# A four-layer graph network on one core: slots of 512 edge rows that hold one tile of nodes, against slots that hold two halves of one tile each

**Profile.** The page is one execution under the profiler, slowest core; times in us unless marked ns, Lnnn a source line. Parts: engine busy times, 40 slices in busy tenths (PEclk is TensorE's granted clock), DMA queues, the critical chain, the costliest instruction groups (busy, mean ns, idle before and its releaser), DMA issues. The chain is left out here.

```text
span 6235.4 us, 118391 instructions
## 1 busy us (share of the span) xinstructions
PE 5007.7 (80%) x27459; PEld 3675.1 (59%) x27459; DVE 4649.8 (75%) x14945; ACT 2859.5 (46%) x9291; POOL 4010.3 (64%) x3603
## 2 busy tenths in 40 slices
PE   2776666656999978888779999999999677788886
PEld 1544444433555565555558888888888555555555
DVE  4966666653888849999657877778777577589995
ACT  0021111115899843333347777777777322233332
POOL 0177777774777627777268888878888133277773
PEclk9999999999999979999879999999999766699998
DMA  5133333333555624444323333333333244244444
GB/s 204 35 92 94 97 95 93 92 83 92 131 132 135 122 71 111 112 113 111 70 74 81 83 83 84 85 81 85 84 83 85 53 121 122 79 110 113 111 112 79
DMA packets 561349, 607.37 MB, mean 97 GB/s; under 512 B 250982, under 2 KB 457606, under 8 KB 558966
## 3 DMA queue, kind: packets, MB, share of 16 engines
q0 software_dynamic: 160448, 249.58, 19.5%
q1 hardware_dynamic: 400822, 356.85, 19.0%
HBM read 416.70 MB, written 197.97 MB: 99 GB/s over the span
## 5 line engine op out<-in xcount | busy, mean ns | idle before, releaser
L647 POOL DMA_INDIRECT l_nodes<-table,l_pay x1536 | 1525.9, 993 | 744.7 <-issue 402.3
L735 PE MATMUL pair<-l_msg,l_hot 128*128 128x384 f32 (+1 forms) x3072 | 1202.7, 537 | 190.3 <-DVE l_msg L805 167.1
L671 ACT ACTIVATE l_scaled<-l_nodes,l_pay 128x160 f32<-128x160 f32 x2560 | 858.1, 415 | 910.3 <-DMA l_nodes<-table,l_pay 698.4
L1360 POOL DMA_INDIRECT att_there<-table2s,att_pay x512 | 820.0, 1602 | 285.6 <-issue 174.4
L735 PEld LDWEIGHTS pair<-l_msg,l_hot 128*128 128x128 f32 x3072 | 576.2, 198 | 619.8 <-issue 432.4
L1360 POOL DMA_INDIRECT att_here<-table2d,att_pay x512 | 560.6, 1095 | 156.1 <-issue 155.8
L442 PE MATMUL pair<-now,place_hot_t 26*128 26x128 f32 x1664 | 658.2, 497 | 0.0
L422 ACT ACTIVATE now<-pair 26x128 f32<-26x128 f32 x832 | 222.2, 267 | 889.7 <-PE pair L440 889.7
L523 POOL DMA_INDIRECT sorted_s<-place_pay,sorted_row x416 | 411.6, 990 | 310.8 <-issue 310.8
L523 POOL DMA_INDIRECT sorted_d<-place_pay,sorted_row x416 | 476.1, 1145 | 126.8 <-issue 126.8
L440 PE MATMUL pair<-place_lo,place_hi 128*26 128x128 bf16 x832 | 234.1, 281 | 330.3 <-DVE place_picked L479 272.2
(11 more groups left out here) (342 smaller groups left out, 12378.0 us busy)
## 6 DMA issues: line engine op xcount, KB each, us to landing
krow<-keyrow SPq DMA_DIRECT2D x104, 512.0 KB, 5.1
agg<-l_acc SPq DMA_DIRECT2D x256, 192.0 KB
value<-att_value SPq DMA_DIRECT2D x128, 320.0 KB, 2.5
sum_value<-value SPq DMA_DIRECT2D x128, 320.0 KB
agg<-l_acc SPq DMA_DIRECT2D x128, 240.0 KB
l_nodes<-table,l_pay POOLq DMA_INDIRECT x1536
sorted_s<-fill SPq DMA_DIRECT2D x8, 2208.0 KB
l_pay<-sorted_s SPq DMA_DIRECT2D x128, 138.0 KB
```

Source lines behind the costliest of these rows:

```text
L647: pool.indirect_dma_start(out=nodes[b][:, g, :], out_offset=None, in_=table, in_offset=bass.IndirectOffsetOnAxis(ap=pay[b][:, g, 1:2].bitc ...
L671: act.activation(scaled[j.mod(2)][:, g, i, :], nodes[b][:, g, :], ACT.Copy, scale=y).then_inc(scaled_made, 1)
L735: mm = pe.matmul(sum_ps[j.mod(2)], hot[j.mod(2)][:, g, :], msg[j.mod(2)][:, g, :], start=(g == 0), stop=(g == G - 1))
L1360: pool.indirect_dma_start(out=rows[:, g, :], out_offset=None, in_=table, in_offset=bass.IndirectOffsetOnAxis(ap=pay[j.mod(4)][:, g, at:at ...
```

**Timings so far.**

- median of 3 runs: 6238.39 us (6224.42 to 6240.1)
- profiled execution: 6237.28 us
- its span: 6235.4 us
- busy PE, PEld: 5007.7 us (80%), 3675.1 us (59%)
- busy DVE: 4649.8 us (75%)
- busy ACT: 2859.5 us (46%)
- busy POOL: 4010.3 us (64%)
- moved by DMA: 607.37 MB in 561349 packets

**Computes.**

```python
def layer0(s, v, edge_attr, edge_feature, W_fc1, W_fc2, src, dst):
    sh1 = SQRT3 * edge_attr / norm(edge_attr)
    w = relu(edge_feature @ W_fc1) @ W_fc2
    w0, w1, w2, w3, w4 = split(w, [64, 128, 160, 192])
    xs, xv = s[dst], v[dst]
    tp = concat(w0 * xs, w3 * (xv . sh1) / SQRT3, (w1 * xs)[:, :, None] * sh1[:, None, :],
                w2[:, :, None] * xv, w4[:, :, None] * cross(xv, sh1) / SQRT2)     # 480 numbers an edge
    agg = segment_sum(tp, src) / 32
    ...
def layer1_and_3(...):                  # silu in place of relu, no cross product: 384 numbers an edge
    agg = segment_sum(edge_feat, edge_dst)
def layer2(...):
    ex = exp(a - segment_max(a, dst)[dst])                                        # 4 heads
    den = segment_sum(ex, dst); agg = segment_sum(ex * h, dst)                    # 160 + 4 numbers an edge
```

**Change tried.** A tile's rows are now padded to half slots of 256 rows. A slot still has 512 rows, 4 a partition, but its two halves may belong to different tiles; 116 slots take the place of 128. In the edge layers and in the weighted sums the four matmuls of `back` form two groups of two, each with a PSUM bank of its own, and there are two carries, two running sums and two stores for each slot. In the edge layers the two carries of a slot are placed among the operations of the next slot's `product`. Loads of the edge layers and of the weighted sums put rows of both halves on each partition, so that each partition's row of a load is two pieces. The attention edges' loop is not edited, and runs over 116 slots.

```diff
@@ -25,8 +25,10 @@
 HI = NT + 1
 G = 4
 SLOT = P * G
-SLOTS = (E + NT * (SLOT - 1)) // SLOT
-SLOTS += SLOTS % 2
+HALF = SLOT // 2
+SLOTS = ((E + NT * (HALF - 1)) // HALF + 1) // 2
+SLOTS += -SLOTS % 4
+HALVES = 2 * SLOTS
 ROWS = SLOTS * SLOT
 WS, WD = 2 + 3 + 64, 2 + 4 + 8 + 16 + 2
 PAIRS = SLOTS // 2
@@ -220,25 +222,25 @@
         ends = [sb(f"tile_ends{k}", [HI, 1]) for k in range(2)]
         runsum = [sb(f"runsum{k}", [HI, P]) for k in range(2)]
         hist = [sb(f"hist{k}", [HI, P]) for k in range(2)]
-        nums = sb("slot_nums", [HI, SLOTS + 2])
-        nums_i = sb("slot_nums_i", [HI, SLOTS + 2], I32)
-        past = [sb(f"past{k}", [HI, SLOTS + 2]) for k in range(2)]
-        tile_of = [sb(f"tile_of{k}", [P, SLOTS + 2]) for k in range(2)]
-        big = sb("row_f", [P, SLOTS])
-        last = sb("last", [P, SLOTS])
+        nums = sb("slot_nums", [HI, HALVES + 2])
+        nums_i = sb("slot_nums_i", [HI, HALVES + 2], I32)
+        past = [sb(f"past{k}", [HI, HALVES + 2]) for k in range(2)]
+        tile_of = [sb(f"tile_of{k}", [P, HALVES + 2]) for k in range(2)]
...
@@ -290,12 +292,12 @@
                                               ALU.mult, ALU.add))
             st.wait(st.n)
             for k in range(2):
-                st.did(dve.tensor_scalar(cnt_i[k][:, :], cnt[k][:, :], float(SLOT - 1), None, ALU.add))
+                st.did(dve.tensor_scalar(cnt_i[k][:, :], cnt[k][:, :], float(HALF - 1), None, ALU.add))
 
                 st.did(dve.tensor_tensor(s.start[k][:, :], runsum[k][:, :], hist[k][:, :], ALU.subtract))
             st.wait(st.n)
             for k in range(2):
-                st.did(dve.tensor_scalar(slots_i[k][:, :], cnt_i[k][:, :], SLOT.bit_length() - 1, None,
+                st.did(dve.tensor_scalar(slots_i[k][:, :], cnt_i[k][:, :], HALF.bit_length() - 1, None,
                                          ALU.arith_shift_right))
             st.wait(st.n)
             for k in range(2):
...
@@ -586,7 +588,7 @@
         scaled = [sb(f"scaled{b}", [P, G, 3, D] if cross else [P, G, 1, D]) for b in range(2)]
         hot = [sb(f"hot{b}", [P, G, P]) for b in range(2)]
         msg = [sb(f"msg{b}", [P, G, fw]) for b in range(2)]
-        acc = [sb(f"acc{b}", [P, fw]) for b in range(2)]
+        acc = [sb(f"acc{b}", [P, fw]) for b in range(4)]
         at_in = [sb(f"attr_t{b}", [P, tw]) for b in range(2)]
         hid = [sb(f"hid{b}", [P, 2 * P]) for b in range(2)]
         bent = sb("bent", [P, 2 * P])
@@ -594,7 +596,7 @@
         sums2, sums3 = ([sb(f"{n}{b}", [P, G, CV]) for b in range(2)] for n in ("sum2", "dot"))
         w_xs = [sb(f"ws{b}", [P, G, CS]) for b in range(2)]
         pay_in, gathered = ([signal(f"{name}_{n}{b}") for b in range(4)] for n in ("pay_in", "gathered"))
-        stored = [signal(f"{name}_stored{b}") for b in range(2)]
+        stored = [signal(f"{name}_stored{b}") for b in range(4)]
         turned, at_copied, hid_made, bent_made, hid_copied, w_made, scaled_made, product_steps, summed, acc_made = (
             signal(f"{name}_{n}") for n in ("turned", "attr_copied", "hid_made", "bent_made", "hid_copied", "w_made",
                                             "scaled_made", "product_steps", "summed", "acc_made"))
@@ -605,25 +607,29 @@
         SCALED = 3 * G if cross else G
         w_ps = [s.pair[b][:, :].rearrange("p (g c) -> p g c", g=G) for b in range(2)]
         turn_ps, hid_ps = s.bank[4][0:CS, :] if cross else s.bank[4][:, 0:P], s.bank[5][:, 0:2 * P]
-        sum_ps = [s.bank[6 + b][:, 0:fw] for b in range(2)]
-        loads = rows.rearrange("(j p g) w -> j p (g w)", p=P, g=G)
-        stores = agg.rearrange("(j p) w -> j p w", p=P)
+        sum_ps = [s.bank[6 + h][:, 0:fw] for h in range(2)]
+        loads = rows.rearrange("(j h p g) w -> j p h (g w)", h=2, p=P, g=G // 2)
+        stores = agg.rearrange("(j h p) w -> j h p w", h=2, p=P)
         block = ctx.enter_context(nc.Block())
 
         def slot(x, eng, j):
             at = j.n if j.r is None else eng.snap(j.times(1))
-            return x[bass.ds(at, 1)].rearrange("a p f -> (a p) f")
+            return x[bass.ds(at, 1)]
 
         @block.sync
         def _(sp):
             def load(j):
                 b = j.mod(4)
                 past(sp, product_steps, j - 4, PRODUCT)
-                sp.dma_start(pay[b][:, :, :].rearrange("p g w -> p (g w)"), slot(loads, sp, j)).then_inc(pay_in[b], 16)
+                sp.dma_start(pay[b][:, :, :].rearrange("p (h g) w -> p h (g w)", h=2),
+                             slot(loads, sp, j).rearrange("a p h f -> (a p) h f")).then_inc(pay_in[b], 16)
 
             def store(j):
-                past(sp, acc_made, j)
-                sp.dma_start(slot(stores, sp, j), acc[j.mod(2)][:, :]).then_inc(stored[j.mod(2)], 16)
+                for h in range(2):
+                    past(sp, acc_made, j - 1, 2, h + 1)
+                    at = 2 * j.mod(2) + h
+                    sp.dma_start(slot(stores, sp, j)[:, h].rearrange("a p f -> (a p) f"), acc[at][:, :]
+                                 ).then_inc(stored[at], 16)
 
             def step(j):
                 if (j + 3).real():
@@ -632,7 +638,7 @@
                     store(j - 1)
 
             turns(sp, step, 3, 1)
-            for b in range(2):
+            for b in range(4):
                 sp.wait_ge(stored[b], 16 * (SLOTS // 2))
 
         @block.gpsimd
@@ -729,12 +735,13 @@
 
             def back(j):
                 past(pe, product_steps, j, PRODUCT)
-                past(pe, acc_made, j - 2)
+                past(pe, acc_made, j - 1, 2)
                 settle(pe, passed)
                 for g in range(G):
-                    mm = pe.matmul(sum_ps[j.mod(2)], hot[j.mod(2)][:, g, :], msg[j.mod(2)][:, g, :], start=(g == 0),
-                                   stop=(g == G - 1))
-                mm.then_inc(summed, 1)
+                    mm = pe.matmul(sum_ps[g // 2], hot[j.mod(2)][:, g, :], msg[j.mod(2)][:, g, :], start=(g % 2 == 0),
+                                   stop=(g % 2 == 1))
+                    if g % 2 == 1:
+                        mm.then_inc(summed, 1)
 
             def step(j):
                 if (j + 2).real():
@@ -758,7 +765,7 @@
                 vec = msg[h][:, :, 96:].rearrange("p g (i c) -> p g i c", i=3)
                 w = w_ps[h]
                 wide = lambda a: spread(a, 2, 3)
-                past(dve, summed, j - 2)
+                past(dve, summed, j - 2, 2)
                 dve.wait_ge(gathered[b], Turn(j.n // 4 * 4, j.r).times(16 * G // 4, 16 * G))
                 y = pay[b][:, :, y_at:y_at + 3]
                 xs, xv = nodes[b][:, :, 0:CS], nodes[b][:, :, CS:].rearrange("p g (i c) -> p g i c", i=3)
@@ -784,10 +791,14 @@
                     hots(0, G)
                     st.wait(at1)
                     at2 = st.did(dve.tensor_tensor(sum2[:, :, :], dots[:, :, 0], dots[:, :, 1], ALU.add))
+                if cross and (j - 1).real():
+                    carry(j - 1, 0)
                 past(dve, w_made, j, 2)
                 if cross:
                     st.wait(at_dot)
                     st.did(dve.tensor_tensor(msg[h][:, :, 0:CS], w[:, :, 0:CS], xs, ALU.mult))
+                    if (j - 1).real():
+                        carry(j - 1, 1)
                     st.did(dve.tensor_tensor(vec[:, :, :, 0:CS], wide(w[:, :, CS:2 * CS]), sc[:, :, :, 0:CS], ALU.mult))
                     st.did(dve.tensor_tensor(vec[:, :, :, CS:CS + CV], wide(w[:, :, 128:160]), xv, ALU.mult))
                     st.did(dve.tensor_tensor(vec[:, :, :, 96:128], wide(w[:, :, 192:224]), crossed[:, :, :, :], ALU.mult))
@@ -811,14 +826,14 @@
                 dve.scalar_tensor_tensor(hid[j.mod(2)][:, :], bent[:, :], 1.0, hid_ps, ALU.add, ALU.mult
                                          ).then_inc(hid_copied, 1)
 
-            def carry(j):
-                b = j.mod(2)
-                col = bass.ds(j.times(1), 1)
-                past(dve, summed, j)
+            def carry(j, h):
+                at = 2 * j.mod(2) + h
+                col = bass.ds(j.times(2, h), 1)
+                past(dve, summed, j - 1, 2, h + 1)
                 if (j - 2).real():
-                    dve.wait_ge(stored[b], Turn((j.n - b) // 2 * 2, j.r).times(8))
-                past(dve, acc_made, j - 1)
-                dve.scalar_tensor_tensor(acc[b][:, :], acc[1 - b][:, :], s.keep[k][:, col], sum_ps[b],
+                    dve.wait_ge(stored[at], Turn(j.n - j.mod(2), j.r).times(8))
+                past(dve, acc_made, j - 1, 2, h)
+                dve.scalar_tensor_tensor(acc[at][:, :], acc[(at + 3) % 4][:, :], s.keep[k][:, col], sum_ps[h],
                                          ALU.mult, ALU.add).then_inc(acc_made, 1)
 
             def step(j):
@@ -826,10 +841,11 @@
                     bend(j + 1)
                 if j.real():
                     product(j)
-                if (j - 1).real():
-                    carry(j - 1)
-
-            dve.memset(acc[1][:, :], 0.0).then_inc(zeroed, 1)
```

(110 more changed lines are left out.)

**Outcome.** Run time went down by 2.3%.

The changed kernel took 6089.61 us (median of 4 runs, 6079.03 to 6105.45) against 6233.98 us before, a ratio of 0.977 with a 95% interval of 0.975 to 0.978. That is faster, by 144 us, and outside the forecast range of 5930 to 6065 us.

A forecast was written before the change was run, and what follows sets the result against it. Each loop was read by its limit: PE in attention edges, DVE in edge layers and weighted sums. Savings of 161 + 15 + 105 - 29 = 252 us gave about 5986 us; it predicted 5988 us, 5930 to 6065.

The forecast's parts named there:

- Attention edges: Attention edges' loop, PE busy 95%: nothing extra to do, twelve slots less at 13.45 us each give back 161 us.
- Second and third edge layers: Edge layers two and three: one more carry makes DVE the limit, 5.47 us a slot, 635 us for 674 each.
- First edge layer: First edge layer: one more carry makes DVE the limit at 5.54 us, taken as 5.7 a slot, 661 us for 688.
- the forecast's strongest rival: All three edge layers: doubled agg stores delay gathers, 6.4 us a slot, kernel about 6282 us; slower given 0.03.
- Weighted sums: Weighted sums' loop: DVE's added carry and small copy make 3.55 us a slot, 412 us for 383, 29 lost; stores fit.
- the fill and the segment maximum: Fill at the start and segment maximum: both shrink with the rows, an estimated 15 us back together.

**Why the prediction was wrong.**

**What happened.** The kernel became 144 us faster where the forecast's sum was 252. The slots that fall away do give their time back: between the two traces the attention edges and edge layers two and three lost 266 us, and the stretches between the loops 28 us more. Two loops grew against that, the first edge layer by 62.7 us and the weighted sums by 73.7 us. That leaves 158 us between these two executions, and 144 us between the medians.

**Attention edges: right.** The forecast took 12 slots of 13.45 us, 161 us; the loop fell from 1710.8 to 1543.1 us, 167.7 us. Of these, 5.0 us lie behind its last gather (58.9 us before, 53.9 after), at a granted clock of 0.75 before and 0.89 after.

**Second and third edge layers: right in kind, a little low.** The forecast was that one more carry (0.607 us; a carry adds the running sum so far to the sums of a half) makes VectorE the limit, at 5.39 us busy and 5.47 us a slot. VectorE was busy 498 of 500 us, and the layers gave back 46.9 and 51.6 us where 39 each was forecast. That the whole second layer comes to 5.45 us a slot, close to 5.47, is in part luck: in its steady stretch a slot took 5.24 us, and the last 36 carries, two a slot, took 111.9 us, about 6.4 us a slot.

**First edge layer: the step that failed.** The forecast added a carry to VectorE's busy time (5.54 us) and a little of the old idle time, 5.7 us a slot and 27 us back. It took the busy sum of the fullest engine as the slot. The slot was 6.54 us and the layer 62.7 us longer, because the change also places the two carries inside the next slot's product, the VectorE operations that make its messages. TensorE may start a slot's sums only when the product has ended; the second carry waits for the last of them, 3.84 us later; four message operations stand behind that carry in VectorE's program and start after it; and the next sums wait for those. VectorE sat idle 71.4 us of 500 in front of the carries, where before it waited 0.2 us. With the two carries moved behind later message operations and all work, loads, stores and PSUM banks kept, the wait fell to 1.0 us, the slot to 5.56 us and the layer from 756.8 to 654.1 us: close to the 661 us that was forecast for a full VectorE. The doubled stores, the forecast's strongest rival, were not the cause: with half the bytes stored in that layer the DMA share fell from 0.51 to 0.41 and the number of gathers in the same 500 us stayed 307. That rival's figure, 6.4 us a slot in all three edge layers, came close to this layer's 6.54 us by another mechanism; in the second layer, whose stores are doubled too, a slot took 5.24 us.

**Weighted sums: right sign, size missed.** The forecast was 3.55 us a slot and 29 us lost. It was 3.93 us and 73.7 us. The term counted VectorE's added carry and copy, and left out ScalarE's table load, which comes once every two slots (1.283 us). Before, it started when TensorE's sums were done, ahead of ScalarE's wait for VectorE's one-hots. In the source the wait for the one-hots stands first in both kernels. In the built program before, the wait for the sums stands ahead of the load, and the other hangs on the activation behind it. The change makes the second wait count two sums a slot, `2 * t`; the register operation that makes this number now carries the wait for the one-hots, ahead of the load. VectorE then waited 1.05 us a slot for the exponentials, in place of 0.38 (43.9 us over 117 slots). With ScalarE's two waits in the other order this was 0.41 us, the slot 3.52 us and the loop 407.1 us, by 27.2 us longer than before: nearly the 29 us that were forecast, though by other parts, as 0.16 us of that slot are a wait for the indirect stores, which the forecast took to fit. The granted clock does not explain the 46.5 us: it was 0.67 before, and 0.50 with either order of the waits. The Trainium skill, in ScalarE: Activation LUTs, What ACT_TABLE_LOAD costs, gives about 1283 ns for the load itself, and the trace agrees (1283 ns); it adds a drain of about 1380 ns for every switch to a different set. Only one function runs in this loop, and no such gap is seen behind the load here: at 5100.47 us a load of 1.28 us began and the activation followed at 5101.76.

**The rest.** 15 us were forecast for the fill and the segment maximum. The stretches outside the loops lost 28.4 us, but hardly there. The first carry started at 1500.4 and 1500.5 us, so the fill gave nothing, and the stretch of the segment maximum, between the attention edges and the sums, gave 3.0 us. 11.0 us are in the node stage behind the first layer, whose granted clock was 0.74 before and 0.82 after, and 7.9 us between the sums and the third layer, at 0.67 before and 0.73 after. So the term was wrong in its place, and nothing shows that these 18.9 us come from the slots.

Main cause of the outcome: twelve slots less give back 266 us in the attention edges and the second and third edge layers, and the first edge layer and the sums take 136 us of it away. In the first edge layer it is a wait loop between two engines: it costs 102.7 us, shown by the moved carries, and without it the layer would have been 40.0 us shorter than before. In the sums a table load that came onto the path costs 46.5 us, shown by the swapped waits, and the other 27.2 us, near the 29 us forecast for the second carry and its copy, no run takes apart.

**What to carry to other kernels.**

When work is moved inside a pipelined loop, add up the loop of waits through it (producer end, other engine's work, consumer, what stands behind the consumer in order) and not only each engine's busy time: here the loop was 6.54 us with the fullest engine at 5.6. Put an operation that waits for another engine as late as its own consumer allows. Look in the built program at what stands between two waits, since a table load or a register operation there can come onto the path without a line of its own having changed.

**What was not expected of the hardware.**

- In the second edge layer VectorE's operations ran up to 6% shorter after the change, the one-hot comparison 280 ns against 299, the sum of products 279 against 283, and the slot was 5.24 us (382 gathers in 500 us) where 5.39 us of busy time had been forecast. No run here tells why.
- In the weighted sums the granted TensorE clock was 0.67 before, in a loop where TensorE was busy 71%, and 0.50 after, its level of 1.2 GHz, with TensorE busy 65%; with ScalarE's waits in the other order it was 0.50 as well, with TensorE busy 72%. VectorE's waits hold none for the sums in any of the three.
- The node stage behind the first edge layer ran 127.6 to 142.2 us with the same instructions at granted clocks from 0.83 to 0.70, a spread of 0.2% of the kernel. No edit of these kernels touches that stage (the run with half the bytes stored, whose node stage gathers twice, is not among them); what sets its clock is open. The end of the attention edges went the same way, 53.9 us at 0.89 and 68.8 us at 0.66.
